# A bitonic sort on VectorE whose compare steps all take the whole array, with no half of it turned while the other is compared

## The chip, the cores and the metric

One core of a Trainium2 chip runs the whole kernel. The metric is the device time of one execution in microseconds (us). A difference in time is told from none if it is over about 0.2%.

## The reference, cut to what matters

The kernel computes a graph attention layer over 12500 nodes and 200000 edges, and after it a mixture of experts over the nodes. The part that the change touches does not appear as such in the reference: it is how the kernel gets the edges into the order that its gather needs.

```python
h = (x @ W).reshape(N, H, F)
row, col = (edge[0], edge[1])
e = leaky_relu(h_l[row] + h_r[col], 0.2)
m = segment_max(e, row, num_segments=N)
ex = exp(e - m[row])
att = ex / maximum(segment_sum(ex, row, num_segments=N)[row], 1e-16)
out = segment_sum(att[:, :, None] * h[col], row, num_segments=N)
```

The edges are drawn at random and come ordered by the other end (`dst`); the segments are over `src`. So the kernel packs bucket, lane and partner of each edge into one key and sorts the keys itself.

## The kernel before, in words

**The sort's data.** There are 128 x 2048 keys of 4 bytes: `COLS` is 2048 columns on each of the 128 partitions, in two buffers `keys[0]` and `keys[1]`. A compare step reads one buffer and writes the other: one `tensor_tensor` with `min` (line 1116) for the near element of each pair and one with `max` (line 1117) for the far one, on VectorE. Partners are `1 << bit` columns apart.

**The runs.** A bitonic sort compares over all distances. VectorE can only pair columns of the same partition, so the kernel turns each 128 x 128 block of the array whenever it has to pair what lies on different partitions. What lies between two such turns is a run of compare steps. Run 0 sorts within the 128 columns of a block and has 28 steps. Then, for each k from 8 to 18, an odd run of k - 7 steps works in the turned layout and an even run of 7 steps in the plain one. That makes runs 0 to 22 (`RUNS.count` is 23), and 28 + 66 + 77 = 171 steps.

**A turn.** After run n, TensorE transposes 16 blocks into PSUM (line 635), ScalarE copies PSUM back to the key buffer, and VectorE goes on with run n + 1. In front of an even run the copy is one `activation` for 1024 columns (line 839). In front of an odd run some columns are to be negated, which sorts them the other way round, and the copy is made of pieces (line 846): 258 for a half in front of run 1, 130 in front of run 3, fewer each time, 1 in front of run 21.

**Halves.** Both TensorE and ScalarE work through the array in two halves of 1024 columns (`HALF`), in this order, whatever VectorE does. TensorE waits for `s_run[0]`, does eight blocks and raises `s_turnd[0]`, and then waits for `s_run[1]` and does the other eight. ScalarE waits for `s_turnd[half]`, copies the half and raises `s_laid[half]`. VectorE waits for `s_laid[half]`. This is where the kernel before has VectorE split its steps: the last two steps of a run are made for one half of the columns and then for the other, so that TensorE can turn the first half while VectorE still compares the second, and the first step of the next run starts on the first half as soon as that is laid. Runs 1, 3 and 5, which have at most three steps, are in halves from end to end. In run 21 the first step pairs columns 1024 apart, and takes the whole array. The steps between are whole.

**Order of work.** Each engine's instructions stand in program order, and each step waits on `s_cmp` for the one before it; there is no scheduler. After the sort VectorE unpacks the keys (lines 1174 to 1176), takes the statistics of the nodes' features and normalises them for the projection by `W`; POOL's gather of edge rows follows when the projected rows are in HBM.

Of the kernel before, what the change touches and what calls it, by code (L numbers as in the profile page):

```python
# [16 lines left out]
ALU = mybir.AluOpType  # L17
# [20 lines left out]
COLS = VB * P  # L38
HALF = COLS // 2
# [87 lines left out]
def gnn_moe(nc, x, src, dst, W, a_l, a_r, gamma, beta, Wr, br, W1, b1, W2, b2, out):  # L127
# [6 lines left out]
    with ExitStack() as ctx:  # L134
# [3 lines left out]
        def sem(name):  # L138
            return ctx.enter_context(nc.semaphore(name))
# [48 lines left out]
        keys = [big.carve(COLS) for _ in range(2)]  # L188
# [136 lines left out]
        s_key, s_cmp, s_unpack = sem("s_key"), sem("s_cmp"), sem("s_unpack")  # L325
        s_run = [sem(f"s_run{i}") for i in range(2)]
        s_turnd = [sem(f"s_turnd{i}") for i in range(2)]
        s_laid = [sem(f"s_laid{i}") for i in range(2)]
# [79 lines left out]
        def _(sp):  # L408
# [19 lines left out]
            def load_records(q, r):  # L428
                if known(q, r, 0):
                    _, _, g = at(q, r)  # L430
                    if later(q, g, 4):
                        sp.wait_ge(s_onehot, g - 3)
                        sp.wait_ge(s_row[r], q * 16 * GT)
                    sp.dma_start(recs[r], table_lanes[:, bass.ds(g * 2 * GT, 2 * GT)]).then_inc(s_rec[r], 16)
# [74 lines left out]
        def _(pool):  # L509
# [11 lines left out]
            def gather(q, r):  # L521
                _, _, g = at(q, r)
                pool.wait_ge(s_rec[r], q * 16 + 16)
                pool.sem_inc(s_poolpassed, 1)
                for t in range(GT):
                    if t == DT and later(q, g, 4):
                        pool.wait_ge(s_msga, g - 3)
                        pool.sem_inc(s_poolpassed, 1)
                    nc.gpsimd.indirect_dma_start(  # L529
                        rows[r][:, t * ROW:(t + 1) * ROW], None, hrows,  # L530
                        bass.IndirectOffsetOnAxis(recs[r][:, 2 * t + 1:2 * t + 2], 0)).then_inc(s_row[r], 16)
# [83 lines left out]
        def _(pe):  # L615
# [76 lines left out]
            def lookup(q, r):  # L692
                _, _, g = at(q, r)
                pe.wait_ge(s_look, g + 1)
                pe.wait_ge(s_turned, g + 1)
                if later(q, g, 2):
                    pe.wait_ge(s_earg, g - 1)
                for t in range(GT):
                    mm = nc.tensor.matmul(look_ps[r % 2][:, t * 2 * HEADS:(t + 1) * 2 * HEADS], turned[r % 2][:, t * P:(t + 1) * P],  # L699
                                          look[r % 2], start=True, stop=True)  # L700
                mm.then_inc(s_q, 1)
# [307 lines left out]
        def _(dve):  # L1009
            v = nc.vector  # L1010
# [37 lines left out]
            for q in range(CS // HCOL):  # L1048
                if q >= 2:
                    dve.wait_ge(s_counted, q - 1)  # L1050
                cs = slice(q * HCOL, (q + 1) * HCOL)
# [55 lines left out]

            compared = [0]

            def step(a, b, cs, bit, mirror, sem=s_cmp):  # L1110
                d = 1 << bit
                x = keys[a][:, cs].rearrange("p (m d) -> p m d", d=2 * d)
                y = keys[b][:, cs].rearrange("p (m d) -> p m d", d=2 * d)
                far = slice(None, d - 1, -1) if mirror else slice(d, None)
                lo, hi = x[:, :, 0:d], x[:, :, far]
                v.tensor_tensor(y[:, :, 0:d], lo, hi, ALU.min).then_inc(s_cmp, 1)  # L1116
                v.tensor_tensor(y[:, :, far], lo, hi, ALU.max).then_inc(sem, 1)  # L1117
                compared[0] += 2 if sem is s_cmp else 1

            halves = [slice(0, HALF), slice(HALF, COLS)]  # L1120
            whole = slice(0, COLS)

            def run(n):


                bits = RUNS.bits[n]
                far = sum(1 for b in bits if 1 << b >= HALF)
                m, at = len(bits), RUNS.home[n]
                first = far if far else 1
                last = max(m - 2, first)  # L1130
                if m <= 3 and not far:
                    first, last = 0, 0
                if far:
                    for half in range(2):
                        dve.wait_ge(s_laid[half], n)
                for i in range(0, first):
                    for part in ([whole] if far else halves):
                        if not far:
                            dve.wait_ge(s_laid[halves.index(part)], n)
                        if i:  # L1140
                            dve.wait_ge(s_cmp, compared[0])
                        step((at + i) % 2, (at + i + 1) % 2, part, bits[i], False)
                for i in range(first, last):
                    dve.wait_ge(s_cmp, compared[0])
                    step((at + i) % 2, (at + i + 1) % 2, whole, bits[i], False)
                for half in range(2):
                    if last == 0:
                        dve.wait_ge(s_laid[half], n)
                    elif half == 0:
                        dve.wait_ge(s_cmp, compared[0])  # L1150
                    for i in range(last, m):
                        if i > last:
                            dve.wait_ge(s_cmp, compared[0])
                        step((at + i) % 2, (at + i + 1) % 2, halves[half], bits[i], False, s_run[half] if i == m - 1 else s_cmp)

            done_steps = RUNS.home[0]
            for k in range(1, 8):
                for bit in range(k - 1, -1, -1):
                    if compared[0]:
                        dve.wait_ge(s_cmp, compared[0])  # L1160
                    if k == 7 and bit == 0:
                        for half in range(2):
                            step(done_steps % 2, (done_steps + 1) % 2, halves[half], bit, False, s_run[half])
                    else:
                        step(done_steps % 2, (done_steps + 1) % 2, whole, bit, bit == k - 1)
                    done_steps += 1
            for n in range(1, RUNS.count):
                run(n)
# [13 lines left out]
            for j in range(2):  # L1182
                for k in range(2):
                    a = (2 * j + k) * D
                    v.tensor_tensor(prod[:, a:a + D], wa_v[:, k, 0:D], a_bc[:, j * D:(j + 1) * D], ALU.mult).then_inc(s_wa, 1)
            dve.wait_ge(s_wa, 4)
            for j in range(2):
                for k in range(2):
                    a = (2 * j + k) * D
# [413 lines left out]
```

## Time and profile before

| | us |
|---|---|
| median of 3 timings | 5815.4 |
| lowest and highest | 5808.73 and 5817.33 |
| the profiled execution, its own time | 5815.35 |
| its span, first to last instruction | 5813.5 |
| of this: from the sort's first step to the unpacking | 61.78 to 582.31 |

Over the whole span TensorE is busy for 77%, VectorE 65%, ScalarE 51% and POOL 47%; the mean granted clock of TensorE is 0.809 of its full speed. These shares say little on the sort, which is 520 of 5814 us and in which VectorE is the engine that does the work. A row of the timeline gives start, duration, engine, line, what is written and read, how many instructions it merges, and in brackets how long the engine had been idle and on whom it waited.

### The profile page before, as it was taken

What the parts mean: (1) busy time and instruction counts of PE and PEld (TensorE: products, weight loads), DVE (VectorE), ACT (ScalarE), POOL (GpSimd) and SP (SyncE); (2) the same over time, 40 slices, a digit from 0 to 9 for tenths busy, and PEclk for the clock granted to TensorE, in tenths of its full rate; (3) what the DMA queues carried; (4) which work ended last, traced back from release to release, by engine and by line L of the source; (5) the groups of instructions that cost most, each with busy time, mean ns of one, the idle gap of its engine ahead of it and who ended that gap; (6) DMA issues with size and microseconds to landing.
All of it is one profiled execution on the core that took longest, in us unless ns stands there. A gap on an engine that the chain in (4) does not pass through costs nothing.

```text
span 5813.5 us, 110387 instructions
## 1 busy us (share of the span) xinstructions
PE 4455.3 (77%) x22407; PEld 3117.1 (54%) x22652; DVE 3763.0 (65%) x10105; ACT 2975.5 (51%) x11152; POOL 2717.6 (47%) x2859
## 2 busy tenths in 40 slices
PE   1221577999999999999999999999938009999910
PEld 1111244666666666666666666666628009999910
DVE  8688647777777777777777777777773312333333
ACT  1410225666666676667666676666622015555510
POOL 0000005666666666666666666666640660000067
PEclk9555787888888888888888888888865559999955
DMA  8000112332333333333333332337660222222245
GB/s 286 0 0 0 50 54 70 79 80 79 82 80 80 80 80 81 80 81 81 79 79 80 80 81 80 80 79 79 79 162 7 83 98 69 70 70 70 70 128 148
DMA packets 333322, 464.81 MB, mean 80 GB/s; under 512 B 123130, under 2 KB 255734, under 8 KB 333030
## 3 DMA queue, kind: packets, MB, share of 16 engines
q0 software_dynamic: 112512, 317.20, 23.2%
q1 hardware_dynamic: 206662, 133.88, 7.6%
q10 hardware_dynamic: 14112, 13.35, 0.7%
q8 instruction: 10, 0.16, 0.0%
q14 instruction: 26, 0.21, 0.0%
HBM read 357.25 MB, written 106.96 MB: 80 GB/s over the span
## 4 chain that ended last, share of the span: by engine, by line
PE 53%; POOL 16%; issue 13%; DVE 11%; ACT 3%; DMA 2%; ACTq 1%; POOLq 0%; DVEq 0%; SPq 0%
PE sums_ps L724 13%; POOL big L529 10%; PE zps L712 7%; PE zps L713 7%; PE zps L803 6%; PE sums_ps L822 6%; PE sums_ps L699 4%; PE tps L681 3%; DVE big L1116 3%; DVE big L1117 3%; POOL ring L604 3%; PE pps L688 2%; POOL routed_x L584 2%; POOL ring L539 2%; ACT big L846 1%
## 5 line engine op out<-in xcount | busy, mean ns | idle before, releaser
L529 POOL DMA_INDIRECT big<-hrows,big x1952 | 1962.5, 1005 | 1931.4 <-DMA hrows<-ring 873.5
L920 ACT ACTIVATE ring<-big,ring 128x64 f32<-128x64 f32 x5856 | 1442.6, 332 | 0.1
L724 PE MATMUL sums_ps<-ring 128*128 128x260 f32 x3904 | 1178.8, 452 | 1.6 <-DVE acc L1326 0.9
L1285 DVE TENSOR_REDUCE ring<-zps 128x2 f32<-128x1024 f32 x976 | 1147.3, 1217 | 43.9 <-issue 38.1
L724 PEld LDWEIGHTS sums_ps<-ring 128*128 128x128 f32 x3904 | 838.4, 227 | 220.0 <-issue 51.5
L712 PE MATMUL zps<-ring,head_sel 12*128 12x512 bf16 x1952 | 755.2, 387 | 64.7 <-issue 62.5
L713 PE MATMUL zps<-ring,big_ident 128*128 128x512 bf16 x1708 | 709.7, 416 | 0.0
L604 POOL DMA_INDIRECT ring<-routed_y,ring x196 | 193.6, 988 | 831.2 <-ACT ring L965 771.8
L910 ACT ACTIVATE ring<-tps 128x512 bf16<-128x512 f32 x488 | 291.3, 597 | 500.7 <-PE tps L681 500.7
L1326 DVE SCALAR_TENSOR_TENSOR acc<-acc,ring,sums_ps 128x65 f32 x1952 | 542.7, 278 | 5.5 <-PE sums_ps L724 4.8
L1274 DVE TENSOR_TENSOR ring<-iota_free,big 128x512 f32<-128x512 f32 x488 | 347.4, 712 | 281.1 <-PE sums_ps L724 274.1
L699 PEld LDWEIGHTS sums_ps<-ring 128*128 128x128 f32 x3904 | 518.9, 193 | 14.1 <-DVE ring L1306 1.2
L699 PE MATMUL sums_ps<-ring 128*128 128x8 f32 x3904 | 467.6, 246 | 0.8 <-DVE ring L1306 0.8
L713 PEld LDWEIGHTS zps<-ring,big_ident 128*128 128x128 bf16 x1952 | 187.7, 96 | 446.3 <-issue 446.3
L681 PE MATMUL tps<-ident,ring 128*128 128x128 f32 x1952 | 398.9, 343 | 30.6 <-DVE ring L1274 30.6
L635 PE MATMUL zps<-ident,big 128*128 128x128 f32 x368 | 89.0, 423 | 435.0 <-DVE big L1117 435.0
L803 PEld LDWEIGHTS zps<-ring 128*128 128x128 f32 x3248 | 395.9, 192 | 14.2 <-ACT ring L995 3.8
L803 PE MATMUL zps<-ring 128*128 128x128 f32 x3248 | 397.3, 275 | 2.8 <-ACT ring L995 2.8
L933 ACT ACTIVATE ring<-ring 128x16 f32<-128x16 f32 x488 | 112.3, 230 | 555.5 <-DVE ring L1350 555.5
L712 PEld LDWEIGHTS zps<-ring,head_sel 12*128 12x128 bf16 x1952 | 177.4, 91 | 402.0 <-issue 389.1
L822 PE MATMUL sums_ps<-big,ring 128*128 x1624 | 383.9, 379 | 0.9 <-issue 0.9
L681 PEld LDWEIGHTS tps<-ident,ring 128*128 128x128 f32 x1952 | 321.0, 177 | 91.4 <-issue 69.3
(206 smaller groups left out, 5482.3 us busy)
## 6 DMA issues: line engine op xcount, KB each, us to landing
big<-hrows,big POOLq DMA_INDIRECT x1952
routed_x<-zero_row SPq DMA_DIRECT2D x1, 25984.0 KB, 79.3
ring<-routed_x SPq DMA_DIRECT2D x203, 128.0 KB, 2.0
routed_y<-ring SPq DMA_DIRECT2D x203, 128.0 KB, 1.7
hrows<-ring ACTq DMA_DIRECT2D x98, 133.0 KB, 1.9
out_dram<-ring SPq DMA_DIRECT2D x97, 128.0 KB, 1.7
ring<-in_x_dram SPq DMA_DIRECT2D x13, 896.0 KB, 5.1
big<-in_L_ffn_W_dram SPq DMA_DIRECT2D x2, 4096.0 KB, 23.4
```

Of the source, the lines that this page charges most:

```text
L529: nc.gpsimd.indirect_dma_start(rows[r][:, t * ROW:(t + 1) * ROW], None, hrows, bass.IndirectOffsetOnAxis(recs[r][:, 2 * t + 1:2 * t + 2], ...
L604: nc.gpsimd.indirect_dma_start(back[j][0:lanes, k * D:(k + 1) * D], None, routed_y, bass.IndirectOffsetOnAxis(back_idx[j][0:lanes, k:k + 1 ...
L681: mm = nc.tensor.transpose(tps[:, t * P:(t + 1) * P], onehot[r1][:, t * P:(t + 1) * P], ident[:, :])
L699: mm = nc.tensor.matmul(look_ps[r % 2][:, t * 2 * HEADS:(t + 1) * 2 * HEADS], turned[r % 2][:, t * P:(t + 1) * P], look[r % 2], start=True ...
L712: nc.tensor.matmul(zb[h], head_sel[:, h * P:(h + 1) * P], pieces_t[r1 % 2], start=True, stop=False)
L713: mm = nc.tensor.matmul(zb[h], big_ident[:, :], absent[r1 % 2], start=False, stop=True)
L724: mm = nc.tensor.matmul(sums_ps[r2 % 2][:, 0:SUMS], onehot[r2][:, t * P:(t + 1) * P], msg[r2 % 2][:, t * SUMS:(t + 1) * SUMS], start=(t == ...
L803: mm = nc.tensor.matmul(zb[s2][:, m * P:(m + 1) * P], w1_now[s2][:, k * HID + m * P:k * HID + (m + 1) * P], ext[s2][:, k * P:(k + 1) * P], ...
L822: mm = nc.tensor.matmul(sums_ps[s2][:, 0:D], ht[s2][:, m * P:(m + 1) * P], w2_s[:, bass.ds(e * (HC * D) + m * D, D)], start=(m == 0), stop ...
L920: ins = nc.scalar.activation(msg[r1 % 2][:, a:a + FEAT], rows[r1][:, t * ROW + h * FEAT:t * ROW + (h + 1) * FEAT], ACT.Copy, scale=msg[r1 ...
L1285: v.tensor_reduce(gmax[:, 2 * half:2 * half + 2], zps[:, half * 1024:(half + 1) * 1024].rearrange("p (h e) -> p h e", h=2), AX.X, ALU.max) ...
L1326: ins = v.scalar_tensor_tensor(a, a, fade_x[r3][:, h:h + 1], sums_ps[r3 % 2][:, h * HF1:(h + 1) * HF1], ALU.mult, ALU.add)
```

## The change

`step` no longer takes a range of columns: every step is one `min` and one `max` over 2048 columns. `run` waits for both halves of the turned array before its first step, and its last step raises `s_run[1]` with `min` and `s_run[0]` with `max`. TensorE's and ScalarE's code stays as it was.

```diff
-            def step(a, b, cs, bit, mirror, sem=s_cmp):
+            def step(a, b, bit, mirror, ends):
                 d = 1 << bit
-                x = keys[a][:, cs].rearrange("p (m d) -> p m d", d=2 * d)
-                y = keys[b][:, cs].rearrange("p (m d) -> p m d", d=2 * d)
+                x = keys[a].rearrange("p (m d) -> p m d", d=2 * d)
+                y = keys[b].rearrange("p (m d) -> p m d", d=2 * d)
                 far = slice(None, d - 1, -1) if mirror else slice(d, None)
                 lo, hi = x[:, :, 0:d], x[:, :, far]
-                v.tensor_tensor(y[:, :, 0:d], lo, hi, ALU.min).then_inc(s_cmp, 1)
-                v.tensor_tensor(y[:, :, far], lo, hi, ALU.max).then_inc(sem, 1)
-                compared[0] += 2 if sem is s_cmp else 1
+                v.tensor_tensor(y[:, :, 0:d], lo, hi, ALU.min).then_inc(s_run[1] if ends else s_cmp, 1)
+                v.tensor_tensor(y[:, :, far], lo, hi, ALU.max).then_inc(s_run[0] if ends else s_cmp, 1)
+                compared[0] += 0 if ends else 2
...
             def run(n):
                 bits = RUNS.bits[n]
-                far = sum(1 for b in bits if 1 << b >= HALF)
                 m, at = len(bits), RUNS.home[n]
-                first = far if far else 1
-                last = max(m - 2, first)
-                if m <= 3 and not far:
-                    first, last = 0, 0
...
                 for half in range(2):
-                    if last == 0:
-                        dve.wait_ge(s_laid[half], n)
-                    elif half == 0:
+                    dve.wait_ge(s_laid[half], n)
+                for i in range(m):
+                    if i:
                         dve.wait_ge(s_cmp, compared[0])
-                    for i in range(last, m):
-                        if i > last:
-                            dve.wait_ge(s_cmp, compared[0])
-                        step((at + i) % 2, (at + i + 1) % 2, halves[half], bits[i], False, s_run[half] if i == m - 1 else s_cmp)
+                    step((at + i) % 2, (at + i + 1) % 2, bits[i], False, i == m - 1)
...
-                    if k == 7 and bit == 0:
-                        for half in range(2):
-                            step(done_steps % 2, (done_steps + 1) % 2, halves[half], bit, False, s_run[half])
-                    else:
-                        step(done_steps % 2, (done_steps + 1) % 2, whole, bit, bit == k - 1)
+                    step(done_steps % 2, (done_steps + 1) % 2, bit, bit == k - 1, k == 7 and bit == 0)
```

On VectorE, run 20 as an example of an even run: its first step, with the wait for the turned halves, in the kernel before.

```order
L1116 TENSOR_TENSOR big<-big 128x8x64 [waits s_laid0]
L1117 TENSOR_TENSOR big<-big 128x8x64
L1116 TENSOR_TENSOR big<-big 128x8x64 [waits s_laid1]
L1117 TENSOR_TENSOR big<-big 128x8x64
L1116 TENSOR_TENSOR big<-big 128x32x32 [waits s_cmp]
```

The same place in the changed kernel.

```order
L1116 TENSOR_TENSOR big<-big 128x16x64 [waits s_laid1,s_laid0]
L1117 TENSOR_TENSOR big<-big 128x16x64
L1116 TENSOR_TENSOR big<-big 128x32x32 [waits s_cmp]
```

Two pairs of instructions with a wait each have become one pair that waits for both halves.

On VectorE, the last two steps of run 20 and the first of run 21 in the kernel before; what reads `s_run` is TensorE, which is not in these rows.

```order
L1116 TENSOR_TENSOR big<-big 128x256x2 [waits s_cmp]
L1117 TENSOR_TENSOR big<-big 128x256x2
L1116 TENSOR_TENSOR big<-big 128x512 [waits s_cmp]
L1117 TENSOR_TENSOR big<-big 128x512
L1116 TENSOR_TENSOR big<-big 128x256x2
L1117 TENSOR_TENSOR big<-big 128x256x2
L1116 TENSOR_TENSOR big<-big 128x512 [waits s_cmp]
L1117 TENSOR_TENSOR big<-big 128x512
L1116 TENSOR_TENSOR big<-big 128x1024 [waits s_laid1,s_laid0]
```

The same place in the changed kernel.

```order
L1116 TENSOR_TENSOR big<-big 128x512x2 [waits s_cmp]
L1117 TENSOR_TENSOR big<-big 128x512x2
L1116 TENSOR_TENSOR big<-big 128x1024 [waits s_cmp]
L1117 TENSOR_TENSOR big<-big 128x1024
L1116 TENSOR_TENSOR big<-big 128x1024 [waits s_laid1,s_laid0]
```

Eight instructions of 512 pairs have become four of 1024. The first `max` of the last step, which lets TensorE start, was the fourth of these instructions and is again the fourth, each of twice the columns. Over the whole sort VectorE's compare instructions go from 468 to 342; the rows of TensorE and ScalarE are the same in both kernels.

## Rows read from the trace of the kernel before

**Rows 1.** The chain that ended last by line from 100 to 760 us.

```profile
by line: DVE big L1116 26.8%; DVE big L1117 25.0%; ACT big L846 12.1%; PE zps L635 6.8%; issue 6.0%; PE zps L654 2.8%; ACTq L876 2.5%; DVE state L1196 2.2%; ACT ring L869 2.0%; ACT big L839 1.7%; DVE ring L1231 1.2%; DVE ring L1227 1.2%; DV
```

**Rows 2.** Groups by line and shape: busy us, mean ns | idle before, releasers.

```profile
L1116 DVE TENSOR_TENSOR big<-big 128x1024 f32<-128x1024 f32 x108 | 132.3, 1225 | 6.9 <-ACT big L846 3.2
L1117 DVE TENSOR_TENSOR big<-big 128x1024 f32<-128x1024 f32 x108 | 131.7, 1219 | 0.0
L1116 DVE TENSOR_TENSOR big<-big 128x512 f32<-128x512 f32 x126 | 87.1, 692 | 94.4 <-ACT big L846 72.2 <-ACT big L839 20.0
L1117 DVE TENSOR_TENSOR big<-big 128x512 f32<-128x512 f32 x126 | 86.4, 686 | 0.0
```

**Rows 3.** Timeline of an ordinary turn, between runs 19 and 20.

```profile
503.61 1.23 DVE L1116 TENSOR_TENSOR big<-big 128x1024 f32<-128x1024 f32 x1
504.76 1.22 DVE L1117 TENSOR_TENSOR big<-big 128x1024 f32<-128x1024 f32 x1
506.01 0.69 DVE L1116 TENSOR_TENSOR big<-big 128x512 f32<-128x512 f32 x1
...
508.69 1.97 PE L635 MATMUL zps<-ident,big 128*128 128x128 f32 x8 [21.93 <-DVE big L1117]
...
510.48 0.69 DVE L1117 TENSOR_TENSOR big<-big 128x512 f32<-128x512 f32 x1
510.69 1.02 ACT L839 ACTIVATE big<-zps 128x1024 f32<-128x1024 f32 x1 [22.82 <-PE zps L635]
...
511.22 1.97 PE L635 MATMUL zps<-ident,big 128*128 128x128 f32 x8 [0.56 <-DVE big L1117]
...
513.23 1.02 ACT L839 ACTIVATE big<-zps 128x1024 f32<-128x1024 f32 x1 [1.51 <-PE zps L635]
514.28 0.69 DVE L1116 TENSOR_TENSOR big<-big 128x512 f32<-128x512 f32 x1 [1.24 <-ACT big L839]
...
515.61 1.22 DVE L1116 TENSOR_TENSOR big<-big 128x1024 f32<-128x1024 f32 x1
```

**Rows 4.** Timeline of the end of run 0 and the first turn.

```profile
126.46 0.69 DVE L1116 TENSOR_TENSOR big<-big 128x512 f32<-128x512 f32 x1
...
127.81 3.68 PE L635 MATMUL zps<-ident,big 128*128 128x128 f32 x16 [70.66 <-DVE big L1117]
...
129.82 34.53 ACT L846 ACTIVATE big<-zps 128x512 f32<-128x512 f32 x516 [127.78 <-PE zps L635]
```

**Rows 5.** Timeline of run 1's second half and the start of run 2's second half.

```profile
164.38 0.69 DVE L1116 TENSOR_TENSOR big<-big 128x512 f32<-128x512 f32 x1 [15.92 <-ACT big L846]
...
165.73 1.97 PE L635 MATMUL zps<-ident,big 128*128 128x128 f32 x8 [15.24 <-DVE big L1117]
...
168.79 0.69 DVE L1116 TENSOR_TENSOR big<-big 128x512 f32<-128x512 f32 x1 [1.91 <-ACT big L839]
```

**Rows 6.** Timeline: the copies in front of runs 3 and 9.

```profile
184.39 18.32 ACT L846 ACTIVATE big<-zps 128x512 f32<-128x512 f32 x260 [15.63 <-PE zps L635]
...
290.71 2.10 ACT L846 ACTIVATE big<-zps 128x512 f32<-128x512 f32 x18 [15.63 <-PE zps L635]
```

**Rows 7.** Timeline: run 21 starts with a wait for both halves.

```profile
532.41 1.02 ACT L846 ACTIVATE big<-zps 128x1024 f32<-128x1024 f32 x1 [1.51 <-PE zps L635]
533.54 1.23 DVE L1116 TENSOR_TENSOR big<-big 128x1024 f32<-128x1024 f32 x1 [3.19 <-ACT big L846]
```

**Rows 8.** Stretches: us, busy PE, PEld, DVE, ACT, POOL, granted PE clock, DMA.

```profile
184.90:186.60 1.70, 1.60 (x8) 1.37 (x8) 0.00 (x0) 1.70 (x32) 0.00 (x0) 0.67 0.00 0
...
420.00:580.00 160.00, 29.81 (x124) 24.14 (x125) 143.32 (x160) 15.73 (x21) 0.00 (x0) 0.52 0.00 0
```

**Rows 9.** Timeline: the first instruction after the sort.

```profile
582.31 1.18 DVE L1174 TENSOR_SCALAR big<-big 128x1952 int32<-128x1952 int32 x1 [3.19 <-ACT big L846]
```

**Rows 10.** Waits: who waited for whom, total us, times, longest.

```profile
POOL big L529 <- DMA hrows<-ring: 873.5, 1, 873.5
```

More of the change, by code:

```diff
@@ L1115, in step @@
                 lo, hi = x[:, :, 0:d], x[:, :, far]
-                v.tensor_tensor(y[:, :, 0:d], lo, hi, ALU.min).then_inc(s_cmp, 1)
-                v.tensor_tensor(y[:, :, far], lo, hi, ALU.max).then_inc(sem, 1)
-                compared[0] += 2 if sem is s_cmp else 1
-            halves = [slice(0, HALF), slice(HALF, COLS)]
-            whole = slice(0, COLS)
+                v.tensor_tensor(y[:, :, 0:d], lo, hi, ALU.min).then_inc(s_run[1] if ends else s_cmp, 1)
+                v.tensor_tensor(y[:, :, far], lo, hi, ALU.max).then_inc(s_run[0] if ends else s_cmp, 1)
@@ L1123, in run @@
+                compared[0] += 0 if ends else 2
             def run(n):
                 bits = RUNS.bits[n]
-                far = sum(1 for b in bits if 1 << b >= HALF)
                 m, at = len(bits), RUNS.home[n]
-                first = far if far else 1
-                last = max(m - 2, first)
-                if m <= 3 and not far:
-                    first, last = 0, 0
-                if far:
-                    for half in range(2):
-                        dve.wait_ge(s_laid[half], n)
@@ L1136, in run @@
[L1136 to L1140, printed above, removed]
-                            dve.wait_ge(s_cmp, compared[0])
[L1142 to L1145, printed above, removed]
@@ L1146, in run @@
                 for half in range(2):
-                    if last == 0:
-                        dve.wait_ge(s_laid[half], n)
-                    elif half == 0:
+                    dve.wait_ge(s_laid[half], n)
+                for i in range(m):
+                    if i:
                         dve.wait_ge(s_cmp, compared[0])
-                    for i in range(last, m):
-                        if i > last:
-                            dve.wait_ge(s_cmp, compared[0])
-                        step((at + i) % 2, (at + i + 1) % 2, halves[half], bits[i], False, s_run[half] if i == m - 1 else s_cmp)
+                    step((at + i) % 2, (at + i + 1) % 2, bits[i], False, i == m - 1)
@@ L1160, in _ @@
                         dve.wait_ge(s_cmp, compared[0])
-                    if k == 7 and bit == 0:
-                        for half in range(2):
-                            step(done_steps % 2, (done_steps + 1) % 2, halves[half], bit, False, s_run[half])
-                    else:
-                        step(done_steps % 2, (done_steps + 1) % 2, whole, bit, bit == k - 1)
+                    step(done_steps % 2, (done_steps + 1) % 2, bit, bit == k - 1, k == 7 and bit == 0)
                     done_steps += 1
```

## The prediction

> **What bounds the kernel now.** I read the chain of waits first, for the question whether the sort is on the path at all. Between 100 and 760 us half of the chain is lines 1116 and 1117, the compare steps, and another fifth is the copies and transposes of the turns (lines 846, 635, 839) [rows 1]. Then what comes behind the sort: VectorE idles for the last copy and then starts on the unpacking at once, at 582.31 [rows 9], and the only engine that idles for long in front of the edge loop, POOL, waits 873.5 us for the projected rows `hrows`, which come behind the sort on VectorE [rows 10]. So a microsecond more in the sort is a microsecond more at the end.
>
> Then the groups by shape. A whole step takes 1225 + 1219 ns and had 6.9 us of idle time in front of its 108 `min`; a half step takes 692 + 686 ns, and in front of those 126 VectorE stood idle for 94.4 us [rows 2]. VectorE is busy for 143.3 of the 160 us from 420 to 580 [rows 8]: it bounds the sort between the turns, and the turns bound it at each of them. The change trades the one for the other, so I read one turn instruction by instruction.
>
> **An ordinary turn before** [rows 3]. Four half steps start at 506.01. TensorE starts on the first half at 508.69, 2.68 us later, while VectorE compares the second. The second half's `max` starts at 510.48; its transposes start at 511.22, 0.05 after the `max` ends; the copy at 513.23; the first compare of the second half of run 20 at 514.28; and the second step of run 20 at 515.61. From the start of step m-1 of a run (its last but one) to the second half's first compare: 514.28 - 506.01 = 8.27. From there to the run's second step: 1.33.
>
> **The same turn after.** A whole step lasts 506.01 - 503.61 = 2.40, its `max` starts 1.15 after its `min`, and TensorE can start 1.22 + 0.05 = 1.27 after that. So the transposes start 2.40 + 1.15 + 1.27 = 4.82 after the same point. Eight of them take 2.00 until a copy can start (508.69 to 510.69), the other eight 3.68 - 1.97 = 1.71 more, as in the one turn of before in which all sixteen follow each other [rows 4]; the second copy and the way to VectorE take 1.05. Sum 9.58: the end of a run costs **+1.31**. The run's first step, whole, costs 2.40 where 1.33 was exposed: **+1.07**. What VectorE saves by larger instructions is already in these two differences.
>
> **The sum over the sort.**
> - The first step as one piece: runs 2, 4, 6, 7 to 20 and 22, 18 times 1.07 = 19.3. In run 21 it is whole before.
> - The ends of runs 7 and 9 to 22: 15 times 1.31 = 19.7.
> - The ends of runs 2, 4 and 6, where ScalarE's pieces are the limit (260 in 18.32 us in front of run 3 [rows 6]): TensorE's first half starts at 4.82 instead of 2.68, and all that follows is moved by it: 3 times 2.14 = 6.4.
> - The end of run 8, copies of 2.10 each [rows 6]: before 8.27 + 2.10 - 1.02 = 9.35; after, copies back to back, 4.82 + 2.00 + 4.20 + 0.03 = 11.05: 1.7.
> - Runs 1, 3 and 5 were in halves throughout. In run 1 the second half's compare starts at 164.38 and the next run's at 168.79, 4.41 later [rows 5]; whole it is 1.15 + 1.27 + 2.00 + 1.71 + 1.05 = 7.18, so 2.77. Run 3 has one step more (1.07), run 5 two: 2.77 + 3.84 + 4.91 = 11.5.
> - The end of run 0: transposes at 127.81 before [rows 4], at 126.46 + 1.15 + 1.27 = 128.88 after: 1.1. ScalarE's 34.53 us behind it only move.
> - The wait for both halves in one instruction: where before had it, VectorE started 0.11 after the copy ended (533.54 against 533.43 [rows 7]); with one semaphore 0.03 [rows 3]. 0.08 at 21 starts of runs: 1.7.
>
> Together 61.4 us. The change removes 126 instructions of VectorE and adds nothing on any other engine's queue. VectorE's idle time is what grows. Nothing waits in a queue behind the waits that grow except the sort itself; POOL, SP and the DMA queues have nothing to do in it.
>
> **What the rows do not show: the clock of sixteen transposes in a row.** The eight transposes of a half take 1.97 [rows 3] in a stretch whose mean granted clock is 0.52 [rows 8], so at the lower level, 1.2 GHz. In one second half TensorE was granted 0.67 in the mean, after the first half's eight had just ended, and the eight took 1.60 [rows 8]; the sixteen in a row of run 0 took 3.68, without such a gain [rows 4]. I take 3.68. Bounded from below, an estimate: at 2.4 GHz throughout the second eight would take half of 1.71, and then the copies are the limit (2.00 + 1.02 against 3.72), which saves 0.70 in each of 18 turns, 12.6 us; with 1.60 for 1.97 it is 0.37 x 18 = 6.7. Above: if the wait on `s_run[1]` between the eights breaks their pipeline, the second takes 1.97, 0.26 x 18 = 4.7 more. The Trainium skill ("TensorE: Matmul & The Clock Gate", Part 1: The HAM clock gate) has the array start each burst after idling at the lower level and rise when it is kept busy; by it the sum would lie between 48.8 and 61.4, and the row of run 0 stands at the upper end.
>
> **Against the median.** The profiled execution took 5815.35, the median of the timings 5815.4. 5815.4 + 61.4 = 5876.8; some of the turns will get a part of the faster clock, as the burst of rows 8 does, so I say **5876**.
>
> **The rivals.**
> 1. The sixteen transposes raise their own clock in most turns. For it: the 0.67 of one burst [rows 8]. Against: the 3.68 of run 0. Then the sum is 61.4 - 12.6 = 48.8, 5864. Chance 0.09.
> 2. The other side: VectorE's time is what the sort costs, and fewer, larger instructions make it faster. Two half steps are busy for 2 x (692 + 686) = 2756 ns, a whole one for 2444; 63 of them save 19.7 us [rows 2], 5796. For it: VectorE is busy 143.3 of 160 us [rows 8]. It decides only if the turn gets no longer, that is, if the next run starts less than 9.60 - 7.20 = 2.40 us after three whole steps' worth of work; rows 3 and 4 make it 4.78. Chance 0.02. The Trainium skill ("VectorE: DVE Perf Modes", The TRN2 errata) states a fixed extra per instruction, with (N + 151) / 0.96 ns for an fp32 `tensor_tensor`; by it 126 instructions fewer give 19.8 us, and the trace agrees with the size, 692 for 512 and 1225 for 1024 elements. What the page's rule leaves out here is the wait.
> 3. The sort's end is covered by something else, and the time stays at 5815. The rows after the sort speak against it: the next instruction starts at once [rows 9], and the gather waits for its result [rows 10]. That would need a wait behind the sort which ends on its own; I find none. That the steps stay split is excluded by the instructions as they stand. Chance 0.02.
>
> **How the numbers follow.** The forecast, a sum of about 61, has 0.87. Faster by over 0.2% (11.6 us, what a measurement of this kernel can tell from none): 0.02, rival 2. Within it: 0.02, rival 3. Slower: 0.96, the forecast with rival 1. The range: below, rival 1 at 5864 and a few us for the timings' own spread (5808.7 to 5817.3): 5860. Above, 61.4 + 4.7 on 5815.4 is 5881.5, with the same allowance 5886.
>
> **What would show it.** In the changed profile: no compare of 512 elements, 171 `min` and 171 `max` of 1024 at 1225 and 1219 ns; one burst of sixteen transposes in each turn, 3.68 long; both copies behind each other, with 0.7 between them; VectorE idle about 4.9 us from the end of the last `max` to the next run in the turns with two plain copies; the unpacking at about 643.7 instead of 582.31; and what follows as long as before. If the bursts last nearer to 2.9, rival 1 is right. If the unpacking comes later by 61 and the end does not, something behind the sort had slack. If VectorE's first compare comes before the second copy ends, I have misread the wait.

## The result, and the profile after

| us | before | after |
|---|---|---|
| median of the timings (how many) | 5816.36 (4) | 5878.44 (4) |
| lowest and highest | 5808.73 and 5819.38 | 5870.0 and 5881.97 |
| ratio of after to before, 95% interval | | 1.0107 [1.0089, 1.0124] |
| the profiled execution, its span | 5813.5 | 5873.5 |
| the unpacking starts at | 582.31 | 642.28 |
| from there to the end of the span | 5231.2 | 5231.2 |

The change makes the kernel slower by 62 us, about 1.1%; 5876 was forecast. In the profiled executions the spans differ by 60.0 us, and the start of the unpacking by 59.97, of which 0.30 were there before the sort's first step (at 61.78 and 62.08). From that step to the unpacking it is 520.5 us before and 580.2 after: the loss of 59.7 lies in the sort, whole, and what follows takes as long as before. That the two rests agree to a tenth is chance: in the ten profiled executions behind this document the rest is between 5227.3 and 5239.0 us, although from the start of the unpacking to POOL's first gather it is always 293.4 to 293.8. So the runs below are compared by the start of the unpacking, and a median can lie some microseconds off it.

The groups of the compare steps in the changed kernel (busy us, mean ns | idle time before, releasers), which answer to [rows 2]:

```profile
L1116 DVE TENSOR_TENSOR big<-big 128x1024 f32<-128x1024 f32 x171 | 209.5, 1225 | 171.5 <-ACT big L846 113.9 <-ACT big L839 52.5
L1117 DVE TENSOR_TENSOR big<-big 128x1024 f32<-128x1024 f32 x171 | 208.4, 1219 | 0.0
```

VectorE's compares are busy for 417.9 us where they were for 437.5, less by 19.6; its idle time in front of them has grown from 6.9 + 94.4 to 171.5, by 70.2. The difference of the two is 50.6, not 59.7. Busy times of neighbouring instructions overlap in the record (a `max` begins 1.15 us after a `min` that lasts 1.23); the overlaps come to 21.5 us before and 14.1 after, so the busy time shrank by 7.4 more than the time did. The other 1.7 are idle time in front of the unpacking, which is no compare: 3.19 before [rows 9], 4.90 after.

The timeline of the changed kernel at the turn between runs 21 and 22, which answers to [rows 3]:

```profile
613.39 1.23 DVE L1116 TENSOR_TENSOR big<-big 128x1024 f32<-128x1024 f32 x1
614.53 1.22 DVE L1117 TENSOR_TENSOR big<-big 128x1024 f32<-128x1024 f32 x1
...
615.81 3.67 PE L635 MATMUL zps<-ident,big 128*128 128x128 f32 x16 [27.53 <-DVE big L1117]
617.81 1.02 ACT L839 ACTIVATE big<-zps 128x1024 f32<-128x1024 f32 x1 [28.48 <-PE zps L635]
619.52 1.02 ACT L839 ACTIVATE big<-zps 128x1024 f32<-128x1024 f32 x1 [0.68 <-PE zps L635]
620.64 1.22 DVE L1116 TENSOR_TENSOR big<-big 128x1024 f32<-128x1024 f32 x1 [4.89 <-ACT big L839]
...
623.04 1.23 DVE L1116 TENSOR_TENSOR big<-big 128x1024 f32<-128x1024 f32 x1
```

A serial chain: the last `max` ends at 615.75, sixteen transposes start 0.06 later, the first copy 2.00 after them, the second 1.71 after the first, and VectorE starts 0.10 after that has ended. VectorE idles for 4.89 us; 4.9 was forecast. The run's second step starts 2.40 after the first. In the turn of [rows 3] it idled 0.58 in front of the first half and 1.24 in front of the second.

The stretches of three bursts of sixteen in the changed kernel (us, busy PE, PEld, DVE, ACT, POOL, granted PE clock, DMA):

```profile
513.20:516.70 3.50, 3.32 (x16) 3.09 (x16) 0.00 (x0) 1.14 (x2) 0.00 (x0) 0.59 0.00 0
615.80:619.50 3.70, 3.67 (x16) 3.27 (x16) 0.00 (x0) 1.02 (x1) 0.00 (x0) 0.50 0.00 0
585.00:588.30 3.30, 3.27 (x16) 3.03 (x16) 0.00 (x0) 1.02 (x1) 0.00 (x0) 0.59 0.00 0
```

Of the 23 bursts, 14 take 3.67 or 3.68 and nine between 3.27 and 3.55; the shorter ones here have a granted clock of 0.59 in the mean, so it rose before they were through. POOL's wait for the projected rows has become longer by 60.2, from 873.5 [rows 10], in the waits of the changed kernel:

```profile
POOL big L529 <- DMA hrows<-ring: 933.7, 1, 933.7
```

### The profile page after: what moved, and what is told of

Same layout as the page of the kernel before. It is cut to its first block, busy times and chain, and to the rows that moved or that the text cites. A ratio compares the mean times of both kernels' runs of the same rounds, so it can differ in the third digit from the quotient of the medians.

```text
span 5873.5 us, 110282 instructions
## 1 busy us (share of the span) xinstructions
PE 4442.6 (76%) x22407; PEld 3117.5 (53%) x22652; DVE 3752.4 (64%) x9979; ACT 2975.9 (51%) x11152; POOL 2716.7 (46%) x2859
## 4 chain that ended last, share of the span: by engine, by line
PE 53%; POOL 16%; issue 13%; DVE 11%; ACT 3%; DMA 2%; ACTq 1%; POOLq 0%; DVEq 0%; SPq 0%
PE sums_ps L724 13%; POOL big L529 10%; PE zps L712 7%; PE zps L713 7%; PE zps L803 6%; PE sums_ps L822 6%; PE sums_ps L699 4%; DVE big L1116 4%; PE tps L681 3%; DVE big L1117 3%; POOL ring L604 3%; PE pps L688 2%; POOL routed_x L584 2%; POOL ring L539 2%; ACT big L846 1%
```

## The experiments

The theory is that of the forecast: the loss is the serial chain of the turns, and it falls apart into first steps (19.3 + 1.4), last steps (28.9) and the short runs. The rivals: it sits in one of these places alone; the fixed cost of VectorE's instructions counts; the clock of the transposes decides.

The medians of the first four runs lie 7 to 8 us below the times that were expected (5858, 5850, 5885 and 5850), while the starts of the unpacking are within 2 us of theirs. The expected times were counted from the changed kernel's median of 5878.44, which is 3.2 above its profiled execution; the rest of the offset lies behind the sort, and its cause stays open.

### First steps in halves again

```diff
...
+                split = m > 3 and 1 << bits[0] < HALF
                 for half in range(2):
                     dve.wait_ge(s_laid[half], n)
-                for i in range(m):
+                    if split:
+                        step(at, (at + 1) % 2, bits[0], False, False, half)
+                for i in range(1 if split else 0, m):
```

Expected: 

> The changed kernel, with the first step of a run in two halves again in the 18 runs of more than three steps (run 21 excepted); the ends of runs stay whole. If the terms of the sum are right, this takes back 18 x (1.07 + 0.08) = 20.7 us: the unpacking starts near 622 us instead of 642.3, and the kernel takes about 5858 us where the changed one takes 5878. If the loss sits only in the transposes that no longer run beside the compares at the end of a run (the rival), the first steps give back nothing and the time stays at 5878. If VectorE's larger instructions are worth their fixed cost (the other rival), it gets slower by 36 instructions x 0.157 us = 5.7 us, 5884.

Measured: 5850.57 us median, 1.0057 [1.0039, 1.0075] of before. The sort ends here, at the unpacking in its timeline, 21.4 us earlier than in the changed kernel (642.28 - 620.9; forecast 20.7):

```profile
L1151 DVE TENSOR_SCALAR big<-big x1: 1177/1177/1177, 620.9 to 620.9; 128x1952 int32<-128x1952 int32 x1
```

A turn of this kernel, in its timeline:

```profile
598.02 1.02 ACT L839 ACTIVATE big<-zps 128x1024 f32<-128x1024 f32 x1 [28.47 <-PE zps L635]
599.08 0.69 DVE L1119 TENSOR_TENSOR big<-big 128x512 f32<-128x512 f32 x1 [3.12 <-ACT big L839]
599.41 1.02 ACT L839 ACTIVATE big<-zps 128x1024 f32<-128x1024 f32 x1 [0.36 <-PE zps L635]
...
600.47 0.69 DVE L1119 TENSOR_TENSOR big<-big 128x512 f32<-128x512 f32 x1
```

VectorE compares the first half while ScalarE copies the second; it waits 3.12 where the whole step waits 4.89 (the burst of transposes in this turn is one of the shorter ones, 3.36). It has 36 more compare instructions than the changed kernel and is faster. What follows the sort took 5854.8 - 620.9 = 5233.9 in this execution; the medians differ by 27.9, more than the sort does, and the spread of the timings (5846 to 5857 here, 5870 to 5882 there) leaves room for that.

### Last steps in halves again

```diff
...
+                last = m - 2 if m > 3 else m
...
-                for i in range(m):
+                for i in range(last):
                     if i:
                         dve.wait_ge(s_cmp, compared[0])
                     step((at + i) % 2, (at + i + 1) % 2, bits[i], False, i == m - 1)
+                for half in range(2 if m > 3 else 0):
+                    for i in range(last, m):
+                        if half == 0 or i > last:
+                            dve.wait_ge(s_cmp, compared[0])
+                        step((at + i) % 2, (at + i + 1) % 2, bits[i], False, i == m - 1, half)
```

The last step of run 0 is in halves too, and a half step's `max` raises `s_run[half]`. That makes 78 more compare instructions than in the changed kernel (the expectation counted 74).

Expected: 

> The changed kernel, with the last two steps of each run of more than three steps and the last step of run 0 in halves again, so that eight blocks are turned while the other half is compared; the first steps stay whole and wait for both halves. By the sum it takes back 19.7 + 6.4 + 1.7 + 1.1 = 28.9 us: the unpacking near 614, the kernel at about 5850 us. By the rival that the wait for both halves in front of a run is what costs, nothing comes back, 5878. By the rival of the instructions' fixed cost it is slower by 74 x 0.157 = 11.6 us, 5890.

Measured: 5842.18 us median, 1.0043 [1.003, 1.0056] of before; the unpacking in its timeline:

```profile
L1161 DVE TENSOR_SCALAR big<-big x1: 1177/1177/1177, 615.0 to 615.0; 128x1952 int32<-128x1952 int32 x1
```

That is 27.3 us earlier than in the changed kernel; forecast 28.9. Both parts of the change cost what the sum gave them, and neither is the whole: 21.4 + 27.3 of 60.0. What is left is 11.3, and the sum had 11.5 for runs 1, 3 and 5, which neither run splits. No run tries that last term by itself; the two timelines below give it.

### Every step in halves, but no turn earlier

```diff
...
-                for i in range(m):
-                    if i:
-                        dve.wait_ge(s_cmp, compared[0])
-                    step((at + i) % 2, (at + i + 1) % 2, bits[i], False, i == m - 1)
+                for i in range(m):
+                    for half in [None] if 1 << bits[i] >= HALF else range(2):
+                        if i:
+                            dve.wait_ge(s_cmp, max(ready) if half is None else ready[half])
+                        step((at + i) % 2, (at + i + 1) % 2, bits[i], False, i == m - 1, half)
```

`ready[half]` is the count of `s_cmp` at which the half's last step is done; the last `max` of the second half raises `s_run[0]`, so TensorE starts as late as in the changed kernel.

Expected: 

> The changed kernel with every step as two half steps, first half and second half in turn, but no turn starts earlier: a run waits for both halves, and TensorE may start only when the second half's last compare is done. 340 more instructions of VectorE and no overlap gained. By the theory that half steps of independent halves start 1.21 us apart, where a whole step takes 2.40, a step costs 0.02 us more and an end of a run little: about 7 us in all, 5885 us, though VectorE's busy time grows by about 53 us (340 instructions x 0.157). By the rival that the fixed cost of an instruction is paid in time, it gets slower by all of these 53 us, 5931.

Measured: 5878.0 us median, 1.011 [1.0088, 1.0131] of before, the same as the changed kernel. The sort ends at 647.7, 5.4 us later than there (forecast 7). The groups of this kernel, and under them four instructions of its timeline:

```profile
L1120 DVE TENSOR_TENSOR big<-big 128x512 f32<-128x512 f32 x340 | 231.7, 682 | 162.6 <-ACT big L846 109.5 <-ACT big L839 53.0
L1127 DVE TENSOR_TENSOR big<-big 128x512 f32<-128x512 f32 x340 | 231.5, 681 | 0.0
```

```profile
617.51 0.68 DVE L1120 TENSOR_TENSOR big<-big 128x512 f32<-128x512 f32 x1
618.11 0.68 DVE L1127 TENSOR_TENSOR big<-big 128x512 f32<-128x512 f32 x1
618.72 0.68 DVE L1120 TENSOR_TENSOR big<-big 128x512 f32<-128x512 f32 x1
619.32 0.68 DVE L1127 TENSOR_TENSOR big<-big 128x512 f32<-128x512 f32 x1
```

The 680 half compares are busy for 463.2 us. The 340 whole ones that they replace (all but run 21's first step) were busy for 415.5, so that is 48 more. But they start 0.60 apart and last 0.68: the next begins before the last one's record ends. Four of them go by in 2.41 us, where a whole step's two take 2.40. So the prediction's rival 2, VectorE's time as the price, has a saving of busy time and not of time: splitting a step costs 0.01 to 0.03 us (5.4 over 170 steps at most) as long as the next instruction is on the other half. Where a half step waits for the one before it on the same half, 1.33 between their starts [rows 3] is the price, not a fixed cost per instruction.

### TensorE busy ahead of each turn, in the changed kernel

```diff
...
+                m = RUNS.steps[n]
+                if m > 3:
+                    pe.wait_ge(s_cmp, counted[0] + 2 * (m - 3))
+                    for _ in range(WARM):
+                        nc.tensor.transpose(tps[:, 0:P], ident[:, :], ident[:, :])
+                counted[0] += 2 * (m - 1)
                 for half in range(2):
                     pe.wait_ge(s_run[half], n + 1)
```

Expected: 

> The changed kernel, with 33 transposes of the identity into a bank that nobody reads, issued on TensorE when three steps of a run are still to come (runs of more than three steps), so that TensorE comes to a turn from work and not from idling. They add work that nobody waits for. If what a turn costs is a chain of transposes at the lower clock and two copies, the bursts of sixteen fall from 3.68 to about 1.9 us, the first copy starts 1.0 instead of 2.0 after the burst's start, and a turn with two plain copies is 1.6 us shorter (the copies then follow each other): about 28 us in all, the unpacking near 616, 5850 us. If the clock doesn't follow, the bursts stay at 3.3 to 3.7 and the time at 5878; if the added transposes overrun VectorE's last compare, it gets slower.

Measured: 5843.2 us median, 1.0045 [1.0028, 1.0063] of before, and 0.6% under the changed kernel. The unpacking starts at 615.7, 26.6 us earlier (forecast 28). A turn in the timeline of this kernel, and the stretch of its burst:

```profile
585.37 5.55 PE L638 MATMUL tps<-ident 128*128 128x128 f32 x33 [20.38 <-DVE big L1125]
...
591.28 1.22 DVE L1125 TENSOR_TENSOR big<-big 128x1024 f32<-128x1024 f32 x1
...
592.55 1.97 PE L643 MATMUL zps<-ident,big 128*128 128x128 f32 x16 [1.63 <-DVE big L1125]
593.68 1.94 ACT L847 ACTIVATE big<-zps 128x1024 f32<-128x1024 f32 x2 [27.59 <-PE zps L643]
595.73 1.23 DVE L1124 TENSOR_TENSOR big<-big 128x1024 f32<-128x1024 f32 x1 [3.23 <-ACT big L847]
```

```profile
592.50:594.60 2.10, 1.97 (x16) 1.73 (x16) 0.00 (x1) 0.92 (x1) 0.00 (x0) 1.00 0.00 0
```

The sixteen take 1.97 at a granted clock of 1.00 (2.4 GHz), not 3.67 at 0.50 (1.2 GHz). So do all 20 bursts behind added transposes (1.96 or 1.97); the three at the ends of runs 1, 3 and 5, which have none, take 3.67 and 3.68. The two copies now follow each other and are the limit, as the lower bound of the forecast had it, and VectorE idles for 3.23, not 4.89. So the turn is a chain through TensorE, at the price of its clock. But a faster clock does not make up for the halves: this is still slower than the kernel before.

### The same in the kernel before

The same added transposes, with other counts of `s_cmp` and 34 of them (23 at the turn of run 7).

Expected: 

> The kernel before the change, with 34 transposes of the identity into an unread bank ahead of each turn (23 in front of the turn of run 7), as in the run of the changed kernel with such transposes. If a turn of before is also a chain of transposes at the lower clock, each second half is laid about 0.9 us earlier: some 19 us in all, the unpacking near 563.5 instead of 582.3, 5797 us. If in the kernel before the transposes are hidden by the compares of the other half, nothing comes of it, 5816.

Measured: 5801.11 us median, 0.9977 [0.9967, 0.9988] of before (5813.3 in the timings beside this run and the three that follow). The unpacking starts at 569.1, 13.2 us earlier; 18.8 was forecast. In five of the 19 turns with two bursts behind the added transposes only the first was fast throughout, 1.09; the second took 1.82, 1.88 and three times 1.97, as here, in the timeline of this kernel:

```profile
545.14 1.09 PE L651 MATMUL zps<-ident,big 128*128 128x128 f32 x8 [2.14 <-DVE big L1133]
...
547.68 1.97 PE L651 MATMUL zps<-ident,big 128*128 128x128 f32 x8 [1.44 <-DVE big L1133]
```

The stretch of that second burst (us, busy PE, PEld, DVE, ACT, POOL, granted PE clock, DMA):

```profile
547.60:549.70 2.10, 1.97 (x8) 1.57 (x8) 1.23 (x3) 0.02 (x1) 0.00 (x0) 0.50 0.00 0
```

TensorE idles 1.44 us between its halves, since it is through with the first sooner, and the second takes the time of the lower clock, at a granted clock of 0.50. The timelines of this kernel and of the kernel before, laid side by side turn by turn, account for the 5.6 that are missing. An undisturbed turn gains 0.88 (1.97 - 1.09), and 20 turns have added transposes: 17.6, not 18.8. Four of the five slow second bursts cost 3.4 (3 x 0.88 + 0.79); the fifth, at the end of run 4, costs nothing, since ScalarE's pieces end last there. In three turns, the last of these four among them, the kernel before already had a shorter second burst, 1.59, 1.75 and 1.64, so 0.9 less was to be gained.

With added transposes in both kernels, the unpacking starts at 569.1 and 615.7: whole steps still cost 46.6 us of the 60. So the clock sets a part of the loss and is not its cause.

### Two steps, and three, of the first half ahead

```diff
-                first = far if far else 1
+                first = far if far else min(2, m - 2)
...
-                for i in range(0, first):
-                    for part in ([whole] if far else halves):
-                        if not far:
-                            dve.wait_ge(s_laid[halves.index(part)], n)
+                for part in [whole] if far else halves if first else []:
+                    if not far:
+                        dve.wait_ge(s_laid[halves.index(part)], n)
+                    for i in range(first):
...
```

The second of these kernels has `min(3, m - 2)`, and also makes the last three steps of a run by halves, not two.

Expected of the first: 

> The kernel before the change, with the first two steps of a run, not one, made for the first half before VectorE turns to the second (runs of more than three steps, run 21 excepted). If VectorE's idle time in an ordinary turn of before, 0.58 in front of the first half and 1.24 in front of the second, is what is left of the turn, a second step of the first half fills the 1.24: about 19 us in 18 turns, the unpacking near 563, 5797 us. By the rival that more half steps cost their fixed time, 34 instructions more, it gets slower by up to 5 us, 5821.

Measured: 5798.39 us median, 0.9977 [0.9967, 0.9987] of before; the unpacking at 563.9, 18.4 us earlier than before (forecast 19), with 36 more compare instructions than before (the expectation counted 34).

Expected of the second: 

> The kernel before the change, with the first three and the last three steps of a run half by half (runs of more than three steps; in run 21 only the last three). The first half then leads by three steps when TensorE gets it, and VectorE should find it laid when it is through with the second: no idle time is left in an ordinary turn, but each chained half step costs 1.33 where a whole step costs 1.20 per half. By that balance about 25 us less than before, the unpacking near 557, 5791 us; if the chained half steps cost more than that, no better than the run with two steps ahead, 5797 or over.

Measured: 5790.19 us median, 0.9954 [0.9937, 0.9971] of before; the unpacking at 557.8, 24.5 us earlier (forecast 25). A turn in the timeline of the second:

```profile
488.60 1.97 PE L635 MATMUL zps<-ident,big 128*128 128x128 f32 x8 [1.89 <-DVE big L1117]
489.06 0.68 DVE L1117 TENSOR_TENSOR big<-big 128x512 f32<-128x512 f32 x1
489.78 0.69 DVE L1116 TENSOR_TENSOR big<-big 128x512 f32<-128x512 f32 x1
490.39 0.68 DVE L1117 TENSOR_TENSOR big<-big 128x512 f32<-128x512 f32 x1
490.60 1.02 ACT L839 ACTIVATE big<-zps 128x1024 f32<-128x1024 f32 x1 [2.84 <-PE zps L635]
491.11 0.69 DVE L1116 TENSOR_TENSOR big<-big 128x512 f32<-128x512 f32 x1
```

No compare in it waits, nor does one in any turn into runs 11 to 20 and 22: while one half is turned, the other is compared, and the turn costs nothing but the chained half steps. What idle time this kernel has left, 62.4 us in front of half steps in its groups, is for 55.4 ScalarE's copies in many pieces in front of runs 1, 3, 5, 7 and 9.

```profile
L1116 DVE TENSOR_TENSOR big<-big 128x512 f32<-128x512 f32 x230 | 158.8, 690 | 62.4 <-ACT big L846 55.4 <-ACT big L839 1.2
```

### Two steps ahead and a busy TensorE together

Expected: 

> Two steps of the first half ahead, as in the run of that kind, and the transposes of the identity ahead of each turn. Each alone is expected to take 19 us from the kernel before; together they should give less than the sum, since the filled idle time is what the faster clock would shorten: about 35 us, the unpacking near 548, 5781 us. If the two hide the same microseconds wholly, it stays at the better of the two, 5797.

Measured: 5788.06 us median, 0.9952 [0.9935, 0.9968] of before; the unpacking at 549.7, 32.6 us earlier (forecast 35). The two alone gave 18.4 and 13.2, so together they give no less than their sum of 31.6, against the expectation. Turn by turn there is an overlap, but a small one: in front of odd runs the gains add up (0.88 and 1.07 alone, 1.94 together, as in the turn into run 15), in front of even runs they give 1.75, 0.20 less, as into run 14. What makes up for it are the slow second bursts: four cost the transposes alone 3.4 us, and here there are two, which cost 0.68 each. The kernel was expected at 5781 and takes 7 us more: 2.4 are missing in the sort, and the rest lies behind it, where the profiled execution took 5239.0 us, the longest of all; why stays open. The sort is 8.1 us shorter than with three steps ahead, the median 2 us, which their intervals cannot tell apart; both are faster than both kernels of the change.

## Why the prediction was right

The forecast was 5876 in 5860 to 5886, the measured median 5878.44. By its own steps:

- **The sort is on the path** [rows 1, 9, 10]. Shown: the unpacking came 59.97 us later and the span was 60.0 longer.
- **Its terms**: the compares of both timelines can be laid side by side, turn by turn. A first step is read from its start (in halves: of the second half) to the second step's, an end from the start of the last step but one to the next run's first compare. The forecasts here include the 1.7 of the double waits, 0.08 where one stands.

| term | forecast | the two timelines | a run of its own |
|---|---|---|---|
| first steps, 18 | 19.3 | 19.2 | 21.4, with 18 of the double waits (forecast 20.7) |
| ends of runs 7 and 9 to 22 | 20.7 | 19.6 | |
| ends of runs 2, 4 and 6 | 6.7 | 6.6 | |
| end of run 8 | 1.8 | 1.7 | |
| end of run 0 | 1.2 | 1.1 | |
| the four rows of ends, without waits | 28.9 | 27.5 | 27.3 |
| runs 1, 3 and 5 | 11.8 | 11.5 (2.61 + 3.91 + 4.98) | none; 11.3 is left by the two runs |
| the sort | 61.4 | 59.7 | |

For the short runs, run 1 as an example, which answers to [rows 5]: its compare and that of run 2 start 7.02 apart in the changed kernel, where 7.18 and the wait were forecast and 4.41 was before.

```profile
165.81 1.23 DVE L1116 TENSOR_TENSOR big<-big 128x1024 f32<-128x1024 f32 x1 [36.68 <-ACT big L846]
...
168.23 3.44 PE L635 MATMUL zps<-ident,big 128*128 128x128 f32 x16 [35.37 <-DVE big L1117]
...
172.83 1.23 DVE L1116 TENSOR_TENSOR big<-big 128x1024 f32<-128x1024 f32 x1 [4.66 <-ACT big L839]
```

- **The burst of sixteen at 3.68** is the term that was a little off: 14 of 23 are as long; nine are shorter by 0.13 to 0.41, 2.6 us in all, against 1.3 by which four bursts of the kernel before were shorter (the prediction saw one of them). In the ordinary turns an end cost 1.37 or 1.38, the wait included, where all bursts had their full length (1.31 at the end of run 22, where the kernel before has the double wait too), 0.90 to 1.25 where the changed kernel's was shorter, and 1.60 to 1.75 where that of the kernel before was. That is most of the 1.7 by which 61.4 was too high; 5876 had allowed for 0.8 of it.
- **The number**: 59.7 on the kernel before's 5816.36 is 5876.1, and 5878.44 was measured. The difference is scatter of what follows the sort, and that the median came out 2.4 us from the forecast, with timings from 5870 to 5882, is in part luck. That the terms came out one by one is not.
- **Rival 1** would have had most bursts faster, near 2.9. By themselves only nine of 23 are shorter, and none is under 3.27; where TensorE is kept busy they take 1.97, and the sort ends 26.6 us earlier. The mechanism exists, its condition was not met in most turns.
- **Rival 2** fell: 340 more, smaller instructions cost 5.4 us of time for 48 us of busy time. The sentence of the Trainium skill on the fixed extra per instruction ("VectorE: DVE Perf Modes", The TRN2 errata) agrees with the durations here, 682 to 692 ns for 512 elements and 1225 for 1024. Taken as a price of time it would be too high by far: two compares that do not wait for each other start 0.60 apart.
- **Rival 3** fell with the first point.

## What to carry to other kernels

What it costs to split a step, so that another engine can start early, is to be read from the distance of starts and not from busy times: here 0.01 to 0.03 us for a step whose halves are independent, and 0.12 more for a half step that waits for the one before it on the same half (1.33 between their starts, not 1.21), against some 2.4 us of a turn that they hide. When an engine idles at a hand-over, count how many steps one half leads by: one step left 1.8 us of each ordinary turn open, three left none. In the changed kernel the bursts on TensorE, each behind 14 us and more of idle time, took the time of the lower clock, 14 of 23 throughout; work that nobody waits for, put ahead of them, bought the higher one. It took 26.6 us off the changed kernel's sort and 13.2 off that of the kernel before.

## What the runs showed of the hardware that was not expected

The granted clock in the profile must be read beside durations. In the kernel with three steps ahead the stretch from 420 to 550 us has a granted clock of 1.00, and every burst of eight in it takes 1.97, as at 0.51 in the kernel before; this kernel's mean clock of 0.849 is the highest of all, and what follows its sort takes 5791.1 - 557.8 = 5233.3 us, no less than before. The stretch, in that kernel:

```profile
420.00:550.00 130.00, 22.49 (x92) 17.69 (x91) 124.50 (x166) 12.66 (x18) 0.00 (x0) 1.00 0.00 0
```

[Rows 4] had this too: the sixteen transposes of run 0 took 3.68 in a stretch for which the trace of the kernel before shows the full clock, as in this part of it (us, busy PE, PEld of line 635, granted PE clock, DMA):

```profile
128.80:129.80 1.00, 1.00 (x7) 1.00 (x6) 1.00 0.00 0
```

The prediction took this row's duration and not its clock, and the duration is what the changed kernel's bursts bore out. In the kernel before with a busy TensorE five second bursts were slow after an idle time of 1.44 us and others, as the 1.09 of most turns show, were not; what decides between them was not tried.
